# Attention pair: another path for the first tile of each group, and a new order of slots

### Which function is being tuned?

```python
# layer 0: theta, phi are 64-channel 1x1 convolutions, the image itself is the value
f = jnp.einsum('ndq,ndk->nqk', t, p) * scale
f = jax.nn.softmax(f, axis=-1)
attn = jnp.einsum('nqk,nck->ncq', f, g).reshape(n, c, h, w)
return x + _conv1x1(attn, W_fuse, b_fuse)
...
# layer 1: group norm over 32 groups, then q, k, v of 128 channels
h_ = group_norm(x, gn_w, gn_b)
scores = jnp.einsum('bic,bcj->bij', q, k) * c ** (-0.5)
attn = jax.nn.softmax(scores, axis=-1)
h_out = jnp.einsum('bcj,bij->bci', v, attn).reshape(b, c, h, w)
return x + conv1x1(h_out, p_w, p_b)
```

### What does the change do?

For the first tile of each group (COPIED), ScalarE writes the exponential to SBUF (e_copied) with 32768 already multiplied in, by adding its logarithm to the bias. ScalarE still writes the high half, now from SBUF; the low half is computed by GpSimd, in the slots of LO_SLOTS, and not by VectorE. The PSUM part of such a tile is free once the exponential has read it. PART repeats every eight slots. In VectorE's slot the normalisation stands ahead of the low half, and the low half is never ahead of the maximum. GpSimd's work in a slot is in another order, and the units v0 and v1, the maximum and the split of x, and the residuals are in other slots.

```diff
...
@@ -24,12 +25,15 @@
 TURNED = 3
-PART = (0, 1, 0, 2, 1, 0, 2, 1, 0, 2, 0, 1, 2, 0, 1, 2)
-SHORT = (0, 8)
+COPIED = 0
+LO_SLOTS = {0: 2, 4: 7, 8: 10, 12: 14}
+PART = (0, 1, 0, 2, 1, 0, 1, 2) * 2
 PARTS = 3
 PAIRS = 3
@@ -39,17 +43,20 @@
 NORM_MAX = 64.0
-UNITS = {0: "gn1", 1: "gn2", 4: "k0", 5: "k1", 6: "q0", 7: "q1", 8: "w0", 9: "mx", 10: "tp0", 11: "w1", 12: "tp1",
-         14: "v0", 15: "v1"}
-STAGE = {"k0": 0, "k1": 1, "q0": 0, "q1": 1, "w0": 0, "w1": 1, "v0": 0, "v1": 1}
+UNITS = {0: "gn1", 1: "gn2", 2: "v1", 4: "k0", 5: "k1", 6: "q0", 7: "q1", 8: "w0", 9: "mx", 10: "tp0", 11: "w1",
+         12: "tp1", 15: "v0"}
+STAGE = {"v1": 0, "k0": 1, "k1": 0, "q0": 1, "q1": 0, "w0": 1, "w1": 0, "v0": 1}
+SPLIT_LAG = {"v1": 2, "k0": 1, "k1": 1, "q0": 1, "q1": 1, "w0": 1, "w1": 1, "v0": 1}
 STAGES = 2
 XR_SLOT = 0
 XS_SLOT = 1
-X_SLOT = 4
-X_LO_SLOTS = (6, 8)
+X_MAX_SLOT = 7
+X_SLOT = 8
+X_LO_SLOTS = (9, 11)
 H_SLOT = 2
 H_LO_SLOTS = (3, 4)
-RES_SLOTS = (3, 7)
+RES_SLOTS = (5, 12)
 PHI_SLOTS = {11: "tp0", 13: "tp1"}
...
@@ -85,8 +95,10 @@
         i, s = divmod(g, SLOTS)
         name = UNITS.get(s)
-        if name in ("tp0", "tp1", "v0", "v1", "mx"):
+        if name in ("tp0", "tp1", "v0", "mx"):
             return int(-1 <= i <= NB - 2)
+        if name == "v1":
+            return int(0 <= i < NB)
         return int(name is not None and 1 <= i <= NB)
...
@@ -208,6 +220,9 @@
         stage = sb("stage", [P, STAGES, HALF])
         e = sb("e", [P, N])
+        e_copied = sb("e_copied", [P, N])
+        neg_shifted, log_e = sb("neg_shifted", [P, 1]), sb("log_e", [P, 1])
+        e_factors = sb("e_factors", [P, GROUP])
         pair = sb("pair", [P, PAIRS, 2, N], F16)
         et = sb("et", [P, SLOTS // GROUP, GROUP, 2 * KB, P], F16)
...
@@ -305,11 +322,16 @@
             def transposes(it, s):
-                t = s - 2
-                if not here(crossed_at, it, t):
+                for t in [t for t in LO_SLOTS if LO_SLOTS[t] == (s - 1) % SLOTS]:
+                    move(it, t if t <= s else t - SLOTS, copied_at, s_copied)
+                if here(crossed_at, it, s - 2):
+                    move(it, s - 2, crossed_at, s_pair)
+            def move(it, t, kind, ready):
+                if not here(kind, it, t):
                     return
                 r = t % GROUP
-                sp.wait_ge(s_pair, before(crossed_at, it, t) + 1)
+                sp.wait_ge(ready, before(kind, it, t) + 1)
                 sp.sem_inc(s_carrier)
@@ -398,6 +420,8 @@
                     last = part_before(it.like, s)
+                    if last is not None and copied_at(last):
+                        pe.wait_ge(s_exp, until_part_before(tile_at, it, s))
                     if last is not None and crossed_at(last):
                         pe.wait_ge(s_pair, until_part_before(crossed_at, it, s))
@@ -439,7 +463,7 @@
                     pe.wait_ge(s_tlo, before(turned_at, it, first + GROUP))
                     if first % SLOTS == 0:
-                        pe.wait_ge(s_split, before(staged_at, it, first))
+                        pe.wait_ge(s_split, before(staged_at, it, first + 3))
                     if first % SLOTS == PHASE:
                         pe.wait_ge(s_split, before(staged_at, it, first + 4))
...
@@ -572,8 +597,15 @@
                 if here(turned_at, it, t):
                     act.wait_ge(s_tr, before(turned_at, it, t))
-                nc.scalar.activation(e[:, :] if here(turned_at, it, t) else s_ps[:, r, :], s_ps[:, r, :], ACT.Exp,
-                                     bias=neg_max[:, t % 4:t % 4 + 1],
+                bias, to = neg_max[:, t % 4:t % 4 + 1], e if here(turned_at, it, t) else s_ps[:, r, :]
+                if here(copied_at, it, t):
+                    m = before(copied_at, it, t)
+                    act.wait_ge(s_copied, m)
+                    nc.scalar.activation(neg_shifted[:, :], bias, ACT.Identity, bias=log_e[:, 0:1]).then_inc(s_shift, 1)
+                    act.wait_ge(s_shift, m + 1)
+                    bias, to = neg_shifted[:, 0:1], e_copied
+                nc.scalar.activation(to[:, :], s_ps[:, r, :], ACT.Exp, bias=bias,
                                      accum_out=den[:, g, t % GROUP:t % GROUP + 1]).then_inc(s_exp, 1)
@@ -589,12 +621,15 @@
             def pair_hi(it, s):
                 t = s - 1
-                if not here(crossed_at, it, t):
+                if not here(tile_at, it, t) or here(turned_at, it, t):
                     return
                 n, r = before(tile_at, it, t), t % GROUP
                 act.wait_ge(s_pair_t[r], 16 * before(same_pair(t), it, t))
+                if here(copied_at, it, t):
+                    nc.scalar.activation(pair[:, r, 0, :], e_copied[:, :], ACT.Copy).then_inc(s_copied_hi, 1)
+                    return
                 nc.scalar.activation(pair[:, r, 0, :], s_ps[:, part(t), :], ACT.Copy,
                                      scale=E_SCALE).then_inc(s_pair_hi, 1)
...
@@ -667,7 +702,7 @@
             def take_lo(it, s):
                 t = s - 2
-                if not here(tile_at, it, t):
+                if not here(tile_at, it, t) or here(copied_at, it, t):
                     return
                 r = t % GROUP
@@ -691,8 +726,8 @@
                 dve.wait_ge(s_exp, before(tile_at, it, first + GROUP))
                 dve.wait_ge(s_scale[layer], 1 if layer else before(mx_at, it, 0))
-                nc.vector.tensor_scalar(den_scaled[:, :], den[:, g, :], v_scale[layer][:, 0:1], E_SCALE, ALU.mult,
-                                        ALU.mult).then_inc(s_den, 1)
+                nc.vector.scalar_tensor_tensor(out=den_scaled[:, :], in0=den[:, g, :], scalar=v_scale[layer][:, 0:1],
+                                               in1=e_factors[:, :], op0=ALU.mult, op1=ALU.mult).then_inc(s_den, 1)
                 dve.wait_ge(s_den, n + 1)
...
@@ -761,13 +796,9 @@
             def body(it):
                 for s in range(SLOTS):
-                    if s - 2 in SHORT:
-                        take_lo(it, s)
-                        maxima(it, s)
-                    else:
-                        maxima(it, s)
-                        take_lo(it, s)
+                    maxima(it, s)
                     normalised(it, s)
+                    take_lo(it, s)
                     take_unit(it, s)
                     reciprocals(it, s)
@@ -792,7 +823,10 @@
             nc.gpsimd.memset(neg_half[:, :], -0.5).then_inc(s_const, 1)
             nc.gpsimd.memset(ones[:, :], 1.0).then_inc(s_const, 1)
-            pool.wait_ge(s_const, 2)
+            nc.gpsimd.memset(log_e[:, :], log(E_SCALE)).then_inc(s_const, 1)
+            nc.gpsimd.memset(e_factors[:, 0:1], 1.0).then_inc(s_const, 1)
+            nc.gpsimd.memset(e_factors[:, 1:GROUP], E_SCALE).then_inc(s_const, 1)
+            pool.wait_ge(s_const, 5)
             pool.wait_ge(s_wload0, 16 * len(LOADS0))
...
@@ -819,7 +853,8 @@
                     layer = int(name[0] == "w")
-                    pool.wait_ge(s_pv, before(group_at, it, 0 if layer else s - s % SLOTS + PHASE))
+                    used = 0 if layer else s - s % SLOTS + (PHASE if name == "v0" else -PHASE)
+                    pool.wait_ge(s_pv, before(group_at, it, used))
                     blocks = slice(GROUP * half, GROUP * (half + 1))
                     hi, lo = (v[layer][:, blocks, :].rearrange("p b c -> p (b c)") for v in (v_hi, v_lo))
...
@@ -874,6 +909,12 @@
                     rest(x_lo[:, cols], xs[:, cols], x_hi[:, cols].bitcast(F32), s_xsplit)
+            def copied_lo(it, s):
+                for t in [t for t in LO_SLOTS if LO_SLOTS[t] == s]:
+                    if here(copied_at, it, t):
+                        pool.wait_ge(s_copied_hi, before(copied_at, it, t) + 1)
+                        rest(pair[:, COPIED, 1, :], e_copied[:, :], pair[:, COPIED, 0, :], s_copied)
             def outputs(it, s):
@@ -883,6 +924,11 @@
                     nc.gpsimd.tensor_tensor(x1[:, cols], x1[:, cols], xr[:, cols], ALU.add).then_inc(s_x1, 1)
+            def second_outputs(it, s):
+                first = s - OUT_LAG
+                half = first // GROUP % 2
+                cols = slice(half * HALF, (half + 1) * HALF)
                 if here(out1_at, it, s):
                     pool.wait_ge(s_taken, before(group_at, it, first) + 1)
@@ -905,11 +951,13 @@
             def body(it):
                 for s in range(SLOTS):
+                    group_norm(it, s)
+                    outputs(it, s)
+                    inputs(it, s)
+                    split_units(it, s)
+                    copied_lo(it, s)
+                    second_outputs(it, s)
                     residuals(it, s)
-                    split_units(it, s)
-                    group_norm(it, s)
-                    inputs(it, s)
-                    outputs(it, s)
             body(It(-1, -1, 0))
```

More of the change, by code:

```diff
@@ L2 @@
 from collections import namedtuple
+from math import log
 import concourse.bass as bass
```

(19 more changed lines are left out.)

### What does the profiler show before the change?

One profiled execution on the slowest core, in us unless ns is written; L12 is line 12 of the kernel. 1 busy time (PEld: TensorE's weight loads), 2 busy tenths in 40 slices (PEclk: granted clock), 3 DMA queues, 4 the chain that ended last, 5 costly groups with the idle time before them and its releaser, 6 DMA issues. The chain is left out here.

```text
span 2083.3 us, 34256 instructions
## 1 busy us (share of the span) xinstructions
PE 1796.7 (86%) x8966; PEld 1202.0 (58%) x8966; DVE 1580.0 (76%) x1778; ACT 1416.0 (68%) x2024; POOL 1006.0 (48%) x1190
## 2 busy tenths in 40 slices
PE   4788888888888889888888888888888888888886
PEld 3465655566555566555556556556555665555554
DVE  4687778777877877777877777877787778778764
ACT  3676677766777766776766777766777667777663
POOL 2544455544555444455444455444555445554442
PEclk9999999999999999999999999999999999999998
DMA  3667776776776777677766777667777667767764
GB/s 71 126 133 137 141 146 144 146 141 123 143 158 137 142 145 131 136 157 141 139 135 140 139 147 155 131 135 142 147 143 145 142 124 142 158 137 144 135 132 86
DMA packets 860084, 286.32 MB, mean 137 GB/s; under 512 B 822304, under 2 KB 823200, under 8 KB 860064
## 3 DMA queue, kind: packets, MB, share of 16 engines
q1 hardware_dynamic: 860064, 286.08, 68.8%
HBM read 50.86 MB, written 17.04 MB: 33 GB/s over the span
## 5 line engine op out<-in xcount | busy, mean ns | idle before, releaser
L392 PE MATMUL o_ps<-et,v_hi 128*128 128x512 f16 x2048 | 700.1, 383 | 105.1 <-DVE x L719 55.5
L665 DVE TENSOR_REDUCE neg_max<-s_ps 128x1 f32<-128x1024 f32 x512 | 624.8, 1220 | 184.0 <-PE s_ps L392 177.6
L575 ACT ACTIVATE s_ps<-s_ps,neg_max 128x1024 f32<-128x1024 f32 x384 | 417.3, 1087 | 262.4 <-DVE neg_max L665 252.4
L682 DVE SCALAR_TENSOR_TENSOR pair<-s_ps,pair 128x1024 f16<-128x1024 f32 x384 | 467.8, 1218 | 83.0 <-ACT pair L598 81.7
L392 PEld LDWEIGHTS o_ps<-et,v_hi 128*128 128x128 f16 x2048 | 202.6, 99 | 363.3 <-issue 143.1
L598 ACT ACTIVATE pair<-s_ps 128x1024 f16<-128x1024 f32 x384 | 393.3, 1024 | 21.6
L392 PE MATMUL o_ps<-et,v_lo 128*128 128x512 f16 x1024 | 391.1, 382 | 0.0
L392 PE MATMUL s_ps<-phi,theta 128*128 128x512 f32 x1024 | 328.9, 444 | 40.3 <-DVE pair L682 38.4
L885 POOL TENSOR_TENSOR x<-x,xr 128x512 f32<-128x512 f32 x64 | 81.6, 1275 | 466.0 <-DVE x L719 466.0
L392 PE MATMUL s_ps<-k_hi,q_hi 128*128 128x512 f32 x512 | 254.2, 497 | 50.7 <-POOL q_lo L803 32.1
L676 DVE SCALAR_TENSOR_TENSOR et<-s_ps,et 128x1024 f16<-128x1024 f32 x128 | 156.5, 1222 | 162.8 <-ACT et L586 162.8
(11 more groups left out here) (105 smaller groups left out, 2778.1 us busy)
## 6 DMA issues: line engine op xcount, KB each, us to landing
rden_row<-rden_dram SPq DMA_DIRECT2D x128, 256.0 KB, 3.8
xs<-in_x SPq DMA_DIRECT2D x32, 512.0 KB, 4.5
phi<-phi SPq DMA_DIRECT2D x64, 256.0 KB, 3.1
out_y<-y_sb SPq DMA_DIRECT2D x64, 256.0 KB, 2.4
et<-pair SPq DMA_TRANSPOSE x384, 4.4
rden_dram<-rden SPq DMA_DIRECT2D x128, 2.0 KB, 1.4
w_f<-in_w_fuse_t SPq DMA_DIRECT2D x1, 64.0 KB, 2.9
ident_sb<-in_ident SPq DMA_DIRECT2D x1, 64.0 KB, 2.2
```

What stands on the lines that cost most here:

```text
L392: mm = pe.matmul(out, lhs_t, rhs, start=start and n == 0, stop=stop and n == len(terms) - 1)
L575: nc.scalar.activation(e[:, :] if here(turned_at, it, t) else s_ps[:, r, :], s_ps[:, r, :], ACT.Exp, bias=neg_max[:, t % 4:t % 4 + 1], acc ...
L665: nc.vector.tensor_reduce(neg_max[:, t % 4:t % 4 + 1], s_ps[:, part(t), :], AX.X, ALU.max, negate=True).then_inc(s_max, 1)
L682: nc.vector.scalar_tensor_tensor(out=pair[:, r, 1, :], in0=s_ps[:, part(t), :], scalar=E_SCALE, in1=pair[:, r, 0, :], op0=ALU.mult, op1=AL ...
```

### How fast was the old version?

| | before |
|---|---|
| time, median of 3 | 2083.33 us |
| the profiled execution: time, span | 2085.32 us, 2083.3 us |
| TensorE busy | 1796.7 us (86%) |
| VectorE busy | 1580.0 us (76%) |
| ScalarE busy | 1416.0 us (68%) |
| GpSimd busy | 1006.0 us (48%) |
| granted TensorE clock, mean | 0.983 of full speed |

### Did it help?

Change in run time: -6.0%.

The kernel after takes 1958.46 us (1956.89 to 1959.96, 4 runs) against 2082.31 us for the kernel before. The ratio is 0.9404 (95% interval 0.9387 to 0.942): 124 us less, or 3.9 us for each of the 32 images. The profiled execution has a span of 1955.1 us, 128.2 us less than before, and a mean granted clock of 0.989 (before: 0.983).

What follows compares the result with a forecast made beforehand. No engine is full; TensorE, busy 86%, idles in a string of waits for others. Direct gain of at most 3.5 us an image, 112 us over 32, about half kept (58 us), gives 2025 us, range 1970 to 2085.

Steps and rivals of the forecast that it cites:

- the wait for a low half: TensorE before scores, PSUM part held by an earlier tile's low half: early release can remove most of 1.5 us an image.
- GpSimd's low half at 2.3 us: Four low halves over 1024 columns on GpSimd: about 2.3 us each, adding 9.3 us an image to its load.
- GpSimd has room: GpSimd's load grows from 31 to 40 us of about 62.4 us an image: it fits, but crowds single slots.
- the stops ahead of value products: TensorE waiting for VectorE to empty o_ps: earlier normalisation saves about 1.2 of 1.8 us and most of 0.9 an image.
- the order of VectorE's list: In each VectorE slot the normalisation now comes ahead of the 1.22 us low half, saving TensorE up to about 1.2 us.
- The missing term: New slots of units and order of GpSimd's work: the prediction named no gain from them and counted nothing.
- about half of it to stay: Of 112 us direct gain over 32 images, 58 us stays, as new waits for GpSimd and ScalarE come up.
- Direct gains: TensorE's waits for normalisations and low halves: at most 3.5 us saved an image, 112 us over 32.
- The rival: GpSimd's low halves delay low parts of h, q, x; TensorE waits 4 to 5 us more, about 2115 us; slower: 0.15.

### Why was the prediction wrong?

The prediction was 2025 us (1970 to 2085); the kernel takes 1958.46. The direction held, and so did what it said of the new path; the size did not, because the new placement stood in the sum at nothing.

**What made the gain.** The kernel is bound by TensorE's stops, and the new path and the new placement remove mostly different ones. The path alone, in the old placement, brings 47 us (2035 us); the placement alone, with the old path, costs 12 us (2094 us); together they bring 124 us. The main cause is the path of the first tile: its low half no longer holds a PSUM part, nor stands ahead of the normalisation that empties o_ps for the next value product. With the new placement in both kernels, the path is worth 136 us (2094 to 1958). These steps follow one another: 66 us come with the exponential in SBUF, the early release, the parts dealt anew and no low half ahead of a maximum, low half still on VectorE ahead of the normalisation (2028 us); 43 us with the normalisation ahead of that low half (1985 us); 27 us with the low half moved to GpSimd (1958 us). The release is needed for the new dealing of the parts: with the low half on VectorE and the PSUM part held until it is done, the kernel took 2428 us against 1985. That bounds its worth from above and does not measure it, since the new dealing has four reuses after two slots an image and the old one two. The placement is what lets the path's gain be cashed: in the old one TensorE waits 44 us in ten images for GpSimd's low parts of h and q (h_lo, q_lo) and for a transposing DMA.

**Right: the wait for a low half.** The prediction had TensorE's wait for a tile's low half (15.3 us in ten images, 1.5 us an image) go; it is gone, and with it every listed stop ahead of scores. It took GpSimd's low half at 2.3 us, by twice a 512-column one; it measured 2.14. It said that GpSimd has room, and GpSimd is busy 65%, with 0.9 us an image (9.4 us in 10.6) of TensorE waiting for h_lo.

**Held for the path, undone by the placement: the stops ahead of value products.** The prediction took 2 us an image off them: 1.2 of the 1.8 us stop for layer 0's normalisation (x), and most of the 0.9 us for layer 1's (y_sb). Together the stops ahead of value products fell only from 33.5 us in ten images to 30.6 in 10.6. Where y_sb stood, TensorE now waits for a transposing DMA or for what the profile doesn't name. The stop for x stayed: 21.5 us in eleven images against 18.1 in ten. With the path alone in the old placement the saving came as priced: the stop for x fell from 1.8 to 0.7 us, and y_sb left the list. The new placement moved a value unit (v0), which TensorE ran just ahead of the stop, to the slot behind it, and that uncovered 1.3 us: the stop is 3.1 us with the placement alone and 2.0 us with both. The prediction read the stop from the old order and did not ask what TensorE does in front of it in the new one. It also credited the order of VectorE's list, which has no effect here, since no low half is left in a slot that normalises.

**The missing term.** The prediction named no gain from the new placement and put it at nothing. Both rows of waits that it took off TensorE's list were there before: q_lo with 9.9 us in ten images, which stays with the path alone (11.0), and k_lo with 6.2 us, which goes with either (q_lo and k_lo are the low parts of layer 1's q and k). And the waits that are new with the path are shorter in it: in the old placement TensorE waits 1.8 us an image for h_lo and 1.5 for a transposing DMA, in the kernel after 0.9 and 0.2. Once the path is there the placement is worth 77 us (2035 to 1958).

**The step that failed: "about half of it to stay", with nothing for the placement.** Direct gains of at most 3.5 us an image, 112 us, were halved to 58 us for new waits on GpSimd and ScalarE. No row carried that factor. For the path in the old placement it came out near, 47 us and 2035 us, and that was luck; for the whole change, 124 us, it did not. The new waits are those for h_lo (9.4 us), for what the profile doesn't name (7.3) and for a DMA (1.8), 18.5 us in 10.6 images or 1.7 us an image, about the half that was feared; but the 1.6 us for q_lo and k_lo, which the sum had left out, made up for it, so that the listed stops fell by 2.8 us an image (7.6 to 4.8), and a stop costs more than its idle time, which the sum left out. TensorE was idle 88.6 us less and busy 39.6 us less with the same matmuls. Part of that is clock: one less the mean clock, times the span, is 35.4 us before (0.017 x 2083.3) and 21.5 us after (0.011 x 1955.1), so up to 14 us. The rest may go with fewer stops (some 9 listed waits an image before, 5.5 after): behind a stop a matmul of 512 columns is recorded as 0.38 us long and the next starts 0.22 us after it (1005.37 and 1005.59 us in the kernel after), so the last one before a stop counts some 0.16 us that the next would have overlapped. By an estimate that is 0.16 x 3.5 x 32, 18 us; no run shows it apart.

**The rival.** The prediction's way to a slower kernel had h, q and x late behind GpSimd's low halves, 2115 us in the end. In the kernel after this costs at most 0.9 us an image, the wait for h_lo (0.3 with the low half on VectorE behind the normalisation). In the old placement there are 1.8 us for h_lo, 1.1 for q_lo (1.0 before) and 1.5 for the DMA, and that kernel is still 47 us faster than before. With the low halves taken off GpSimd there, the wait for the DMA goes, so it was theirs; but 17.0 us for h_lo in ten images stay and q_lo grows to 28.0, so that their share in these two is open. What stays open is how the two halves of the placement, the slots of the units and the order within GpSimd's slots, share what they bring; they were not tried apart.

### What carries over to other kernels?

Where no engine is full, add up the stops of the fullest one and ask of each what the change does to both its sides: when the awaited thing is ready, and what work still covers the wait. A buffer that is held through three passes can be worth a write elsewhere that frees it after the first. Judge a rearrangement together with the change it serves: this placement is a loss of 12 us by itself, and worth 77 us (2035 to 1958) once the path is there.

### What did the runs show of the hardware?

**A longer stop of TensorE costs twice.** With the placement alone, behind a stop of 3.10 us, the granted clock went from 1.00 to 0.50, 1.2 GHz, and was back at 1.00 four windows of 1 us after the one in which it fell. With the low half on VectorE ahead of the normalisation, a stop of 3.1 us brought it down in every image. In the kernel before, whose longest stop is 1.8 us, it fell 13 times in the 28 images between 100 and 1850 us; in the kernel after, where it is 2.0 us, 6 times in some 30: behind the stop that ended at 710.34 us it fell, behind the one that ended at 1005.37 us it stayed at 1.00, and what decides it is not shown. The low half put behind the normalisation shortened the stop from 3.1 to 1.95 us and took the stops for y_sb (15.9 us in ten images) away; the kernel took 43 us less, half of it busy time of TensorE. That TensorE's clock is halved by idleness and given back by activity is what the Trainium skill says too (TensorE: Matmul & The Clock Gate, Part 1); the clock of 1.00, 0.50 and again 1.00 around the stop of 3.10 us agrees.

**VectorE with two SBUF inputs and GpSimd exclude each other.** In the run with the low half on VectorE behind the normalisation, GpSimd's addition beside it took 2.19 us, against 1.27 us in the kernel after:

```profile
1004.36 1.22 DVE L710 SCALAR_TENSOR_TENSOR pair<-e_copied,pair 128x1024 f16<-128x1024 f32 x1
1004.52 2.19 POOL L930 TENSOR_TENSOR x<-x,xr 128x512 f32<-128x512 f32 x1 [3.20 <-DVE x L760]
```

It works in the other direction too. den_scaled became an operation with two SBUF inputs, and in the kernel after it waits for a GpSimd operation that is under way; on 128x4 elements it takes a median of 0.58 us, where the form with one input took 0.22:

```profile
1028.34 1.29 POOL L837 TENSOR_TENSOR k_lo<-stage,k_hi 128x512 fp32r<-128x512 f32 x1
```

```profile
1028.68 0.97 DVE L729 SCALAR_TENSOR_TENSOR den_scaled<-den,v_scale,e_factors 128x4 f32<-128x4 f32 x1
```

It started 0.34 us after k_lo and ended within 0.02 us of it. The Trainium skill (SBUF — State Buffer, SBUF: two separate sides) describes this as an exclusive lock: a VectorE operation with two SBUF inputs and a GpSimd operation that reads SBUF do not share, the one that comes second blocks. The traces agree. By the same page of the Trainium skill (Who interferes with whom), an operation with at most one SBUF input, outside certain fast modes, leaves GpSimd alone. The trace agrees for the low halves from PSUM: a GpSimd low half at 1006.54 us in the kernel after, with one of VectorE's at 1006.60 beside it, took 2.15 us, its usual time. So the low half from SBUF was better placed on GpSimd than its 2.14 us against 1.22 suggest.
